# Streamed operands 256 bytes behind the held ones in each stretch of 512

### What does this kernel compute?

```python
x = x + attn(cond(x, itok_B_0_15, cond_weights), Wq, Wk, Wv, Wo)   # cond: einsum('bct,bcd->bdt', x, W[condition])
x = x + ffn(cond2(x, itok_B_0_7, W, Wr, A, B), W, bias, A, Bf, coeffs, scales)
# attn: 32 query heads, 8 key heads of 16, rotary, causal softmax, output projection
# cond2: base product + top-2 of 8 experts of rank 16;  ffn: product + bias + sum of 16 rank-16 updates
```

### What does the change do?

Two row buffers, `rowinv` (128 bytes in each partition) and `ids` (64 bytes), are declared behind `bc` instead of before `hT`. The held group starts 960 + 256 = 1216 bytes in (`const`, `cond_sb`), which is 192 in a stretch of 512, and its buffers are all multiples of 512 bytes. The four row buffers take 128 + 128 + 128 + 64 = 448 bytes, the two that stay 256. So the streamed group starts 448 bytes behind the held one (modulo 512) before, and 256 bytes behind after. The buffers after it (`a2r_sb` and on) keep their addresses.

```diff
         rowmax = sb("rowmax", [P, 2, 2 * HKV])
         rowsum = sb("rowsum", [P, 2, 2 * HKV])
-        rowinv = sb("rowinv", [P, 2, 2 * HKV])
-        ids = sb("ids", [P, TILES], I32)
 
         hT_hi, hT_lo = pair_of("hT", [P, C, 2, P])
         Kbd_hi, Kbd_lo = pair_of("Kbd", [P, 2, HKV, P])
         oT_hi, oT_lo = pair_of("oT", [P, REP, 2, SEQ_PER_TILE, S])
         fw_hi, fw_lo = pair_of("fw", [P, C, FW_ROW])
         bc_hi, bc_lo = pair_of("bc", [P, D])
+        rowinv = sb("rowinv", [P, 2, 2 * HKV])
+        ids = sb("ids", [P, TILES], I32)
```

### Where does the old version spend its time?

The page is one execution under the profiler, slowest core; times in us unless marked ns, Lnnn a source line. Parts: engine busy times, 40 slices in busy tenths (PEclk is TensorE's granted clock), DMA queues, the critical chain, the costliest instruction groups (busy, mean ns, idle before and its releaser), DMA issues.

```text
span 294.2 us, 6369 instructions
## 1 busy us (share of the span) xinstructions
PE 284.1 (97%) x2272; PEld 268.6 (91%) x2272; DVE 206.4 (70%) x490; ACT 132.1 (45%) x289; POOL 182.7 (62%) x174
## 2 busy tenths in 40 slices
PE   7999899799999999999999999999999999999995
PEld 6598789688999999999999999999999998998994
DVE  0489779885767588576967587758857695848554
ACT  1468464635471437425653347242743465233221
POOL 4068869767894659583875479475867388574010
PEclk9999999999999999999999999999999999999998
DMA  7980361033102140113202320314011301203011
GB/s 229 377 281 21 109 162 40 15 59 111 40 20 54 51 133 3 31 42 111 78 20 53 108 77 10 58 35 157 2 30 45 105 5 26 49 2 107 36 38 71
DMA packets 35073, 22.06 MB, mean 75 GB/s; under 512 B 21474, under 2 KB 29282, under 8 KB 34914
## 3 DMA queue, kind: packets, MB, share of 16 engines
q1 hardware_dynamic: 33346, 18.73, 22.2%
q10 hardware_dynamic: 1600, 2.91, 3.0%
q0 software_dynamic: 96, 0.01, 0.0%
HBM read 16.40 MB, written 5.24 MB: 74 GB/s over the span
## 4 chain that ended last, share of the span: by engine, by line
PE 70%; POOL 15%; DVE 11%; issue 2%; ACT 1%; DVEq 0%; POOLq 0%
PE b_qkv L1084 28%; PE b_out L1084 14%; PE b_s L1084 8%; PE b_po L1195 4%; POOL QT_lo L336 3%; PE b_mix L1098 3%; POOL q_sum L357 3%; POOL Kbd_lo L376 3%; POOL wqkv_raw L341 3%; DVE wqkv_raw L764 2%; DVE rope_sin L758 2%; DVE rowmax L770 2%; PE b_s L1180 2%; PE b_out L1261 2%; POOL wqkv_raw L346 2%; PE b_po L1180 2%
## 5 line engine op out<-in xcount | busy, mean ns | idle before, releaser
L341 POOL TENSOR_TENSOR wqkv_raw<-wqkv_raw,rowmax 128x512 f32<-128x512 f32 x32 | 34.1, 1067 | 61.1 <-DVE rowmax L770 61.1
L1084 PE MATMUL b_qkv<-hT_hi,wqkv_hi 128*128 128x256 f32 x192 | 53.9, 281 | 0.0
L1084 PE MATMUL b_qkv<-hT_lo,wqkv_hi 128*128 128x256 f32 x192 | 53.6, 279 | 0.0
L1084 PE MATMUL b_qkv<-hT_hi,wqkv_lo 128*128 128x256 f32 x192 | 53.6, 279 | 0.0
L556 ACT ACTIVATE wqkv_raw<-wqkv_raw 128x512 f32<-128x512 f32 x32 | 20.2, 630 | 63.6 <-POOL wqkv_raw L341 63.5
L346 POOL TENSOR_TENSOR wqkv_raw<-wqkv_raw,rowinv 128x512 f32<-128x512 f32 x32 | 33.7, 1053 | 8.0 <-DVE rowinv L778 8.0
L1084 PEld LDWEIGHTS b_qkv<-hT_hi,wqkv_hi 128*128 128x128 f32 x192 | 36.1, 188 | 1.0 <-DVE hT_lo L723 0.8
L1084 PEld LDWEIGHTS b_qkv<-hT_hi,wqkv_lo 128*128 128x128 f32 x192 | 36.5, 190 | 0.0
L1084 PEld LDWEIGHTS b_qkv<-hT_lo,wqkv_hi 128*128 128x128 f32 x192 | 36.1, 188 | 0.0
L376 POOL TENSOR_TENSOR Kbd_lo<-kT_lo,const 128x512 fp32r<-128x512 f32 x32 | 35.0, 1104 | 0.5
L764 DVE TENSOR_TENSOR wqkv_raw<-b_s,const 128x512 f32<-128x512 f32 x32 | 22.1, 690 | 13.3 <-PE b_s L1084 13.0
(11 more groups left out here) (195 smaller groups left out, 776.8 us busy)
## 6 DMA issues: line engine op xcount, KB each, us to landing
xt<-x_dram SPq DMA_DIRECT2D x16, 256.0 KB, 3.8
wfull<-xT_dram SPq DMA_DIRECT2D x8, 512.0 KB, 3.5
out_dram<-afbf_sb SPq DMA_DIRECT2D x16, 256.0 KB, 2.1
wqkv_raw<-wqkv_dram ACTq DMA_DIRECT2D x3, 512.0 KB, 7.4
wfull<-wf_dram SPq DMA_DIRECT2D x1, 1024.0 KB, 9.3
v_scratch<-vst SPq DMA_DIRECT2D x16, 64.0 KB
w2b_raw<-wo_dram SPq DMA_DIRECT2D x1, 1024.0 KB, 5.9
Vbd<-v_scratch SPq DMA_DIRECT2D x64, 16.0 KB, 2.2
```

Source lines behind the costliest of these rows:

```text
L341: nc.gpsimd.tensor_tensor(att[:, u % 2], att[:, u % 2], m, ALU.subtract).then_inc(sm["shifted"], 1)
L1084: last = nc.tensor.matmul(dst, a, b, start=(first and c == 0 and n == 0), stop=(final and c == len(chunks) - 1 and n == 2))
```

### What were the times without the change?

| what | before |
|---|---|
| median of 3 runs | 296.79 us (296.55 to 296.81) |
| profiled execution: its own time | 296.26 us |
| its span, first to last instruction | 294.2 us |
| mean granted TensorE clock | 0.997 |
| PE busy | 284.1 us (97%), 2272 products |
| PEld busy | 268.6 us (91%) |
| DVE busy | 206.4 us (70%) |
| POOL busy | 182.7 us (62%) |
| ACT busy | 132.1 us (45%) |
| chain that ended last | PE 70%, POOL 15%, DVE 11% |

### Faster or slower?

The kernel now needs 0.73% more time.

| | before | after |
|---|---|---|
| median | 296.70 us | 299.07 us |
| ratio after / before | | 1.0073 (1.0054 to 1.0093) |
| profiled execution, its own time | 296.26 us | 298.77 us |
| its span | 294.2 us | 296.7 us |
| mean granted TensorE clock | 0.997 | 0.998 |

Medians are over all executions of a kernel, while ratios leave out those that took over 1.5% longer than its fastest.

The account below looks back on a forecast made before the run. The prediction took TensorE to bound the kernel, through the rate of its products. With no instruction, wait or byte added and no offset effect seen, its likeliest sum was 0; it forecast 296.3 us, range 292.8 to 298.2.

Parts of the forecast that it names:

- TensorE bounds the kernel: Steady part: waits run from product group to product group, so only the rate of a product can change the time.
- the row buffers cost the same in either place: Small operations off TensorE that read and write the moved row buffers: claimed to cost the same, no change.
- three offsets show no difference: fw's chunks, the scores' Kbd slices and w2b2 with wfull: no readable difference by offset, so no change likeliest, chance 0.40.
- sum 0: Whole kernel, likeliest case: the changed distance adds and removes nothing; chance 0.40 of staying within 0.2%.
- the same 6%: w2b2 with wfull, offset 0: 512 columns at 0.23 us, read as 6% over the 213 ns.
- 4 ns of the loss comes and goes at one fixed offset: 256-column products: of 7 to 11 ns lost over 107 ns, 4 ns varies (114 or 118 ns) at the same offsets.
- The way to faster: Roughly 1,200 products lose their 4 ns at exactly 256: 5 us off, 292, or half that; chance 0.36.
- the way to slower: 192 key and value products gain 4 ns, 1,200 others a little over 1 ns: 0.8 + 1.5 us, 299; chance 0.24.

### Why was the prediction wrong?

The main cause: the new distance made the products of 256 streamed columns slower, because they run at 256 bytes behind as they do at 0. For them the distance between the starts of the streamed and the held operand counts in a stretch of 256 bytes, not 512. The kernel before had 448, which is 192 in a stretch of 256, one of the few good places for 256 columns; the kernel after has 256, which is 0, among the slow ones. Key and value products went from 2.73/24 = 114 ns to 2.87/24 = 120 ns, query products from 118 to 120, the output projection's from 115 to 118 ns to 118 to 121. A pair of tiles grew by 0.42 us (32.00 to 32.42), and the sum of these products' growth is 0.42 us. The kernel went from 296.70 to 299.07 us, a ratio of 1.0073 (1.0054 to 1.0093).

What shows it: with 192 bytes of padding in the buffers' old place the kernel took 296.79 us, ratio 0.9994 to the kernel before, the row buffers still moved. With padding ahead of both groups, so that the streamed one had its old place but the distance was still 256, it took 299.86 us, 1.0088. At 192 bytes behind it took 296.75 us, and its products ran at the rate of 448. With TensorE alone, chains of such products took 2.87 us at 0 and at 256, 2.73 at 192 and at 448.

Point by point:

- That TensorE bounds the kernel, so that only the rate of a product can change the time: right in the steady part, where the whole growth of a pair is in the products. From 104.5 to 225.1 us the kernel lost 1.6 us, the other 0.9 us ahead of it and behind it.
- That the row buffers cost the same in either place: right, by the run with padding.
- That three offsets show no difference, so that the likeliest case is no change (sum 0): this is the step that failed. The 24 key and value products it put at nothing cost 0.14 us more in each pair, and all products of a pair 0.42 us. Each of the three comparisons was blind to the effect. The first was `fw`, the streamed buffer of the output layers, whose chunks alternate between 448 and 192 and where any three products in a row take 0.44 us. Such a triple, from one product with `fw_lo` to the next, holds two products of one chunk and one of the next, so it mixes the two offsets in the first place. Those two offsets are the same one of 256, and the streams there are 320 columns wide, a width at which TensorE alone showed 3.52 to 3.53 us for 24 products at all of 0, 64, 128 and 192. The second was the product of `w2b2` with `wfull`, at offset 0 with 512 columns, found to lie "the same 6%" above its column count as the products of 256 columns. But it was another width, for which 0 is the best distance tried (5.45 us for 24) and 192 the worst (5.62). Different widths can't be compared for an effect of a few nanoseconds. The third was the scores, which take 0.71 us for six products whichever slice of `Kbd` they stream. A slice begins 128 bytes behind the last one, but every group of six streams one slice at 192 and one at 64 in a stretch of 256, so all groups hold the same two distances and can't differ by them.
- That 4 ns of the loss comes and goes at one fixed offset: right as a reading, wrong as an argument. It was taken as a sign that offsets don't matter. The runs show both: a good distance permits a fast steady rate of 114 ns, in which a chain may or may not fall; with TensorE alone every chain at 0 and 256 took 2.87 to 2.88 us, save the first of a run, which began at 213 ns a product. A cost that varies at one setting may still be one that the setting permits or forbids.
- The way to faster, that exactly 256 might remove the 4 ns from all products: it did the reverse, and took the fast rate away from those that had it. It had been given more weight than the way to slower.
- The way to slower was right in kind: it had the key and value products lose their freedom from the loss (4 ns each, 0.8 us; measured 6 ns) and the others a little over 1 ns (measured 2 ns for query products, 3 ns for the output projection's), and came to 299. That the sum met the measured time so closely is in part luck: it took 1,200 other products of 256 columns where the traces have 1,152 - 192 = 960, its rates were too small, and outside the steady part slower products cost the kernel less than 0.42 us a pair. It was given too small a chance, and the range ended at 298.2.

With hT alone put back at its old distance, the other streamed buffers left at 256, the kernel took 297.81 us, ratio 1.0014 (1.0000 to 1.0028). Its key and value products ran at 2.73 us for 24 again and its output projection stayed at 2.88: the loss is shared between hT and the others. Part of what came back is not loss undone, since its query products ran at 5.46 us for 48, faster than the 5.65 of the kernel before.

The Trainium skill says in "TensorE: Matmul & The Clock Gate", section "Step-by-step: what each phase is for", that the streamed operand and the weight load have two independent read ports, and that loading the next weights takes nothing from the running product. If that were the whole of it, the distance between the two could not matter. It did here, by 6 ns in 114 with no other engine at work, and the measurement decides. In the trace of the kernel before, the weights of one product were loaded from 121.89 us, while the product before it, begun at 121.88, was running. That these two reads get in each other's way in SBUF is the reading that fits; no run took the weight load away, so the mechanism is argued and not shown. Shown is that the time depends on the difference of the two addresses, with a period of 256 bytes, and that a good distance does not by itself fix which of its two rates a chain takes.

### What carries over to other kernels?

Where TensorE is busy for nearly the whole span, measure the placement of streamed against held operands by the start-to-start time within chains of one width. Sweep the distance in a small kernel of TensorE alone before choosing it: 16 bytes made 5 ns in some 115, and the good distances differ with the number of streamed columns. And treat any insertion of a small buffer ahead of a large one as a change of such distances, since taking 192 bytes away from ahead of them cost 0.7% here.

Before an accidental comparison in a trace is used as evidence of no effect, ask whether its two cases really differ in what the effect may depend on: these two were 256 bytes apart, which was the period.

### What did the runs show of the hardware?

- The time of a product of 256 columns repeats in the distance of its operands with a period of 256 bytes: 2.87, 2.83, 2.84 and 2.73 us for 24 products at 0, 64, 128 and 192, and 2.87, 2.83, 2.85 and 2.73 at 256 more.
- One distance can have two steady rates. At 192, over a held buffer at 192, one chain of 24 took 2.83 us and the next 2.73, with other products ahead of them. In the whole kernel the query products ran at 5.65 us for 48 with all streamed buffers at the good distance (448 or 192), and at 5.46 with only hT there. What decides between the two stays open.
- The dependence changes with width, by the four distances 0, 64, 128 and 192: none at 320 columns (3.52 to 3.53 us for 24), 2 ns a product at 328, 7 ns at 512, where 0 is the best and 192 the worst, the other way round from 256 columns.
